# Reordering the start of a graph-network kernel, and wide matmuls for its bias columns

### What is the reference?

```python
h = relu(layernorm(x))                       # per node, eps 1e-5
for l in range(3):                           # first network, three layers
    s = h @ attn_w[l, :256]; t = h @ attn_w[l, 256:]
    score = leaky(s[:, :, None] + t[:, None, :] + attn_b[l], 0.2)
    attn = softmax(where(adj + eye > 0, score, -inf))
    n = layernorm(h + attn @ h) * g1[l] + beta1[l]
    ff = gelu(n @ W1[l] + b1[l]) @ W2[l] + b2[l]
    h = layernorm(n + ff) * g2[l] + beta2[l]
x = x + h
h = relu(layernorm(x))                       # second network
p = h @ W.T
score = leaky(p @ a1 + swap(p @ a2), 0.2)
out = x + elu(softmax(where(adj == 0, -1e9, score)) @ h)
```

### What does the change do?

The first normalisation's statistics and their small arithmetic for groups 1 and 2 are issued at other places (`first_stats`, `first_small`); in window -1 the scores and mask of stage 1 come behind the statistics of stage 0's aggregation, and their maximum behind the normalised rows `yb`. GpSimd's scaling of `g1` comes behind the first group's small arithmetic, and its first product with `yb` behind the low part. ScalarE issues the loads of `g1`, `beta1`, `b2` as rows, of W1 of layer 1 and of W2 of layer 0 after the first group is normalised, and normalises group 1 in step 3 in place of step 0 of window -2. `hidden_bias` multiplies the bias column, broadcast over 128 columns, with W1 in 512-column matmuls (4 in place of 32 one-column ones); VectorE takes the diagonal of each 128 by 128 block. The bias of layer 1 moves from window -1 to window 1, that of layer 2 stays in window 2. The diff, with most context lines left out, and with them the declaration of the new semaphore `b1_sum`:

```diff
--- before.py
+++ after.py
@@ -262,6 +262,7 @@
+        bias_banks = [(psH[0], psH[1]), psG, psG]
         first_adj = [adjin[:], adj1[:], le1[:].bitcast(I32), lpts[:].bitcast(I32)]
...
@@ -485,11 +487,12 @@
                 pe.wait_ge(cols_in, 16 * 2 * L)
-                bank = psH[0] if l < 2 else psG[1]
-                for m in range(MF):
+                if l >= 1:
+                    pe.wait_ge(g_ok, stage(0, l, MF, MG + 1))
+                for h in range(2):
                     for c in range(KD):
-                        last = pe.matmul(bank[:, l * MF + m:l * MF + m + 1], raw1[l][c][:, m * P:(m + 1) * P],
-                                         be1col[:, l, c:c + 1], start=(c == 0), stop=(c == KD - 1))
+                        last = pe.matmul(bias_banks[l][h][:], be1col[:, l, c:c + 1].broadcast_to((P, P)),
+                                         raw1[l][c][:, h * T:(h + 1) * T], start=(c == 0), stop=(c == KD - 1))
                 last.then_inc(b1_ps, 1)
...
@@ -569,9 +572,9 @@
                 if first(it, k) and k == 0:
-                    pe.wait_ge(b1_ok, 2)
-                if first(it, k) and k == 3:
-                    pe.wait_ge(b1_ok, 3)
+                    pe.wait_ge(b1_ok, 1)
+                if first(it, k) and k in (2, 3):
+                    pe.wait_ge(b1_ok, k)
                 if first(it, k) and k == 4:
...
@@ -598,8 +601,6 @@
                         aggregate(pts, xs[(k + 1) % SLOTS], agg_ps)
-                    if step == 2 and first(it, k) and k == -1:
-                        hidden_bias(1)
                     if 0 < step < LAG2 and has(it, k - 1):
...
@@ -634,8 +635,8 @@
                     hidden_bias(0)
-                if first(it, k) and k == 2:
-                    hidden_bias(2)
+                if first(it, k) and k in (1, 2):
+                    hidden_bias(k)
                 if first(it, k) and k == 3:
...
@@ -702,6 +703,8 @@
                                   .broadcast_to((P, L))).then_inc(attn_in, 16)
+            def load_more():
                 for dst, src in ((rows[:, :, 0], g1), (rows[:, :, 1], beta1), (b2row, b2)):
...
@@ -788,7 +791,7 @@
                         kink(lrl, lscol[:, GB:2 * GB]).then_inc(l_kink, 1)
-                    if step == 0 and has(it, k + 3) and layer(k + 3) == 0:
+                    if has(it, k + 3) and layer(k + 3) == 0 and step == (3 if first(it, k) and k == -2 else 0):
                         g = (k + 3) // PER * SLOTS + (k + 3) % PER
...
@@ -823,6 +826,8 @@
+                if first(it, k) and k == -3:
+                    load_more()
                 if first(it, k) and k == -1:
...
@@ -905,8 +910,15 @@
                 dve.wait_ge(b1_ps, l + 1)
-                bank = psH[0] if l < 2 else psG[1]
-                dve.tensor_tensor(b1col[:, l, :], bank[:, l * MF:(l + 1) * MF], b1raw[:, l, :], ALU.add).then_inc(b1_ok, 1)
+                if l >= 1:
+                    dve.wait_ge(b1_sum, l)
+                for m in range(MF):
+                    part = bias_banks[l][m // 4][:, m % 4 * P:(m % 4 + 1) * P]
+                    last = dve.tensor_tensor_reduce((lrl, lv)[m // 4][:, m % 4, :], part, ident[:], 1.0, 0.0, ALU.mult, ALU.add,
+                                                    b1col[:, l, m:m + 1])
+                last.then_inc(b1_sum, 1)
+                dve.wait_ge(b1_sum, l + 1)
+                dve.tensor_tensor(b1col[:, l, :], b1col[:, l, :], b1raw[:, l, :], ALU.add).then_inc(b1_ok, 1)
...
@@ -1008,6 +1020,29 @@
+            def first_stats(it, n):
+                g = n // PER * SLOTS + n % PER
+                if first(it, n):
+                    dve.wait_ge(first_in[g], 16)
+                    if g >= 1:
+                        dve.wait_ge(relu_ok, g)
+                else:
+                    dve.wait_ge(x_in, landed(it, g))
+                stats(xs[g] if first(it, n) else xin, st0, 0, GB).then_inc(p_stats, 1)
+                dve.wait_ge(p_stats, group(it, g, 2, 1))
+                mean_var(st0, mv0).then_inc(p_stats, 1)
+            def first_mask(it, n):
+                g = n // PER * SLOTS + n % PER
+                if first(it, n):
+                    dve.wait_ge(edges_in[g], 16)
+                else:
+                    dve.wait_ge(adj_in, landed(it, g))
+                dve.tensor_tensor(mask0[g % SLOTS][:], first_adj[g] if first(it, n) else adjin[:], neg_eye[:].rearrange("p (a j) -> p a j", a=1)
+                                  .broadcast_to((P, GB, P)), ALU.is_le).then_inc(mask0_ok, 1)
             def window(it, k):
...
@@ -1020,17 +1055,14 @@
                 for step in range(MF):
-                    if step == 0 and has(it, k + 2):
+                    ahead = first(it, k) and k == -1
+                    if step == 0 and has(it, k + 2) and not ahead:
                         score_half(it, k + 2, 0, q - (phase <= 1))
                         score_half(it, k + 2, 1, q - (phase <= 1))
-                    if step == 0 and has(it, k + 2) and layer(k + 2) == 0:
-                        g = (k + 2) // PER * SLOTS + (k + 2) % PER
-                        if first(it, k + 2):
-                            dve.wait_ge(edges_in[g], 16)
-                        else:
-                            dve.wait_ge(adj_in, landed(it, g))
-                        dve.tensor_tensor(mask0[g % SLOTS][:], first_adj[g] if first(it, k + 2) else adjin[:], neg_eye[:].rearrange("p (a j) -> p a j", a=1)
-                                          .broadcast_to((P, GB, P)), ALU.is_le).then_inc(mask0_ok, 1)
+                    if step == 0 and has(it, k + 2) and layer(k + 2) == 0 and not ahead:
+                        first_mask(it, k + 2)
+                    if step == 0 and first(it, k) and k == -2:
+                        first_stats(it, 1)
                     if step == 0 and l1 and phase == 2:
...
@@ -1042,9 +1074,13 @@
                         mean_var(st1, mv1).then_inc(y_ok, 1)
+                    if step == 1 and ahead:
+                        score_half(it, k + 2, 0, q - (phase <= 1))
+                        score_half(it, k + 2, 1, q - (phase <= 1))
+                        first_mask(it, k + 2)
                     if step == 1 and l1 and phase == 1:
                         second_half(it, k, q, 0)
-                    if step == 2 and has(it, k + 2):
+                    if step == 2 and has(it, k + 2) and not ahead:
                         dve.wait_ge(kink_ok, stage(it, k + 2, 1, 1))
...
@@ -1059,6 +1095,9 @@
                         last.then_inc(n_ok, 1)
+                    if step == 2 and ahead:
+                        dve.wait_ge(kink_ok, stage(it, k + 2, 1, 1))
+                        scores_and_max(rl, vv, nmax).then_inc(max_ok, 1)
                     if step == 3 and has(it, k - 1):
...
@@ -1083,17 +1122,8 @@
                         mean_var(st3, mv3).then_inc(l_stats, 1)
-                    if step == 5 and has(it, k + 4) and layer(k + 4) == 0:
-                        g = (k + 4) // PER * SLOTS + (k + 4) % PER
-                        if first(it, k + 4):
-                            dve.wait_ge(first_in[g], 16)
-                            if g >= 1:
-                                dve.wait_ge(relu_ok, g)
-                        else:
-                            dve.wait_ge(x_in, landed(it, g))
-                        stats(xs[g] if first(it, k + 4) else xin, st0, 0, GB).then_inc(p_stats, 1)
-                        dve.wait_ge(p_stats, group(it, g, 2, 1))
-                        mean_var(st0, mv0).then_inc(p_stats, 1)
+                    if step == 5 and has(it, k + 4) and layer(k + 4) == 0 and not (first(it, k) and k in (-3, -2)):
+                        first_stats(it, k + 4)
                     if step == 5 and at_end(it, k):
...
@@ -1113,8 +1143,10 @@
-                if first(it, k) and k in (-2, -1, 2):
-                    hidden_bias(min(k + 2, 2))
+                if first(it, k) and k == -2:
+                    first_stats(it, 2)
+                if first(it, k) and k in (-2, 1, 2):
+                    hidden_bias(max(k, 0))
                 if first(it, k) and k == 3:
...
@@ -1219,10 +1251,12 @@
             pool.tensor_scalar(big_eye[:], ident[:], -BIG, None, ALU.mult).then_inc(eyes, 1)
-            pool.wait_ge(cols_in, 16 * 2 * L)
-            apart(pool)
-            pool.tensor_scalar(g1s[:], g1col[:], WSCALE, None, ALU.mult).then_inc(g1s_ok, 1)
             pool.wait_ge(made, 2)
+            def scale_cols():
+                pool.wait_ge(cols_in, 16 * 2 * L)
+                apart(pool)
+                pool.tensor_scalar(g1s[:], g1col[:], WSCALE, None, ALU.mult).then_inc(g1s_ok, 1)
...
@@ -1266,16 +1300,31 @@
+            def score_const(it, n):
+                pool.wait_ge(score_cols, stage(it, n, 2, 2))
+                apart(pool)
+                pool.tensor_scalar(kcol[:], scol[(n) % SLOTS][:, GB:2 * GB], abk[:, layer(n), 0:1], None,
+                                   ALU.add).then_inc(kcol_ok, 1)
+            def first_small(it, n):
```

(29 more changed lines are left out.)

### What did one profiled run look like?

How to read it: one execution, slowest core, us unless ns; L and a number is a source line. 1 busy time by engine, 2 the same in 40 slices (tenths; PEclk the granted TensorE clock), 3 DMA queues, 4 the chain that set the end, 5 groups by cost and what they waited for, 6 DMA issues and landing times.

```text
span 2465.8 us, 48330 instructions
## 1 busy us (share of the span) xinstructions
PE 2400.0 (97%) x16104; PEld 1695.9 (69%) x16104; DVE 2013.9 (82%) x7199; ACT 2025.9 (82%) x4205; POOL 1674.1 (68%) x1610
## 2 busy tenths in 40 slices
PE   5999999999999999999999999999999999999995
PEld 3666767777677767777677776777767776677764
DVE  6777888788878888878887789878888878888867
ACT  4868788888887888788888788878897879887876
POOL 3546676668776787666866678766785768765774
PEclk9999999999999999999999999999999999999997
DMA  6111221113211232112311132212221113211211
GB/s 194 27 35 40 69 56 23 39 44 82 57 39 23 53 86 52 31 39 57 82 35 40 31 78 69 40 27 57 68 67 25 39 44 82 57 35 27 50 43 63
DMA packets 299385, 129.89 MB, mean 53 GB/s; under 512 B 211072, under 2 KB 297856, under 8 KB 299136
## 3 DMA queue, kind: packets, MB, share of 16 engines
q1 hardware_dynamic: 294640, 122.21, 21.0%
q10 hardware_dynamic: 4496, 4.60, 0.6%
HBM read 59.66 MB, written 16.78 MB: 31 GB/s over the span
## 4 chain that ended last, share of the span: by engine, by line
PE 82%; DVE 6%; ACT 6%; POOL 4%; issue 1%; DMA 0%; ACTq 0%; DVEq 0%; POOLq 0%; SPq 0%
PE psY L558 35%; PE psH L542 30%; PE psG L521 6%; PE psG L542 4%; PE psT L515 2%; PE psT L508 2%; PE psG L623 1%; PE psT L623 1%; ACT psH L753 1%; PE psT L510 1%; ACT ghi L753 1%; ACT rr L731 1%; ACT xs L731 1%; POOL rb L1325 1%; POOL xs L1300 1%
## 5 line engine op out<-in xcount | busy, mean ns | idle before, releaser
L558 PE MATMUL psY<-w2h,ghi 128*128 128x256 f16 x3072 | 838.0, 273 | 8.3 <-DVE rr L953 4.4
L558 PE MATMUL psY<-w2l,ghi 128*128 128x256 f16 x3072 | 837.9, 273 | 0.0
L558 PE MATMUL psY<-w2h,glo 128*128 128x256 f16 x3072 | 837.9, 273 | 0.0
L753 ACT ACTIVATE ghi<-psH,b1col 128x512 f16<-128x512 f32 x672 | 463.9, 690 | 312.4 <-PE psH L542 308.8
L943 DVE TENSOR_TENSOR glo<-psH,ghi 128x512 f16<-128x512 f32 x672 | 458.6, 684 | 253.7 <-ACT psH L753 253.6
L542 PE MATMUL psH<-hth,w1h 128*128 128x512 f16 x1344 | 510.4, 380 | 6.1 <-DMA htl<-nhl 5.9
L542 PE MATMUL psH<-htl,w1h 128*128 128x512 f16 x1344 | 510.3, 380 | 0.0
L542 PE MATMUL psH<-hth,w1l 128*128 128x512 f16 x1344 | 510.1, 380 | 0.0
L753 ACT ACTIVATE psH<-psH,b1col 128x512 f32<-128x512 f32 x672 | 444.9, 662 | 0.0
L558 PEld LDWEIGHTS psY<-w2h,ghi 128*128 128x128 f16 x3072 | 300.7, 98 | 105.0 <-DVE glo L943 8.2
L558 PEld LDWEIGHTS psY<-w2l,ghi 128*128 128x128 f16 x3072 | 300.8, 98 | 94.4
(11 more groups left out here) (190 smaller groups left out, 4716.5 us busy)
## 6 DMA issues: line engine op xcount, KB each, us to landing
x<-in_x_dram SPq DMA_DIRECT2D x32, 512.0 KB, 4.9
out_dram<-ob SPq DMA_DIRECT2D x30, 512.0 KB, 2.9
xin<-in_x_dram SPq DMA_DIRECT2D x28, 512.0 KB, 3.6
adj<-in_adj_dram SPq DMA_DIRECT2D x31, 256.0 KB, 3.3
adjin<-in_adj_dram SPq DMA_DIRECT2D x30, 256.0 KB, 4.0
xs<-in_x_dram SPq DMA_DIRECT2D x4, 512.0 KB, 10.5
x<-in_L_gnn_W_dram SPq DMA_DIRECT2D x4, 512.0 KB, 7.4
hth<-nhl SPq DMA_TRANSPOSE x96, 3.2
```

The source lines that it names most:

```text
L558: last = pe.matmul(psY[b // 2][:, b % 2 * D:(b % 2 + 1) * D], g[:, c, b * P:(b + 1) * P], w[:, l, c, :], start=(c == 0 and n == 0 and b % ...
L753: last = act.activation(dst, bank[:], ACT.Gelu, bias=b1col[:, layer(k), m:m + 1], scale=1.0 / WSCALE)
```

### How long did it take before?

| what | value |
|---|---|
| time, median of 3 runs | 2466.16 us (2466.14 to 7847.97) |
| the profiled execution: its own time, its span | 2467.64 us, 2465.8 us |
| mean granted clock of TensorE | 0.991 |
| TensorE matmuls (PE) busy | 2400.0 us, 97% |
| VectorE (DVE) busy | 2013.9 us, 82% |
| ScalarE (ACT) busy | 2025.9 us, 82% |
| GpSimd (POOL) busy | 1674.1 us, 68% |
| chain that ended last, by engine | PE 82%, DVE 6%, ACT 6%, POOL 4% |

### What did the forecast say?

Bounded by one serial chain before TensorE's first full stage and by TensorE itself after it. 2.5 + 5.3 - 1.7 - 1.0, about 5 us off 2466.16, gave 2461.2 us, range 2456.0 to 2467.0.

### Did it help?

Change in run time: +0.45%.

The changed kernel takes 2476.84 us (median of 6 runs, 2476.25 to 2479.16), the kernel before 2466.04 us beside it. The ratio is 1.0045, with a 95% interval of 1.0032 to 1.0058: 10.8 us slower, 0.45%. The profiled executions took 2476.31 us (span 2474.5) and 2467.64 us (span 2465.8), so the two traces differ by 8.7 us of the 10.8; the trace of before is one of its longer executions.

The account below looks back on a forecast made before the run.

Parts of the forecast that it names:

- A wide bias costs 1.73 us there: In the full stages, a layer's wide bias costs 1.73 us by the later aggregation; the second layer's, moved in, costs 1.7.
- the early aggregation's 3.78 us: In the first stage's chain, 2,048 columns of wide matmuls at 3.78 us replace 6.96 us of one-column matmuls.
- About 1 us goes to the vector engine's extra reads: In the sum for the whole kernel, the vector engine's extra reads take about 1 us off the gain.
- the forecast 1.8 us: At the start, the vector engine reads eight diagonals, about 1.8 us by its 0.29 us rows.
- The third layer gains about 5.3 us: In the full stages, 4.45 us of narrow matmuls, 0.3 for the column and 2.3 of clock loss give way to 1.73.
- The front is 4 to 6 us earlier: Front of the first stage's chain: earlier normalisation, later loads and wide matmuls make it 4 to 6 us earlier.
- I leave 2.5 us of gain: At the start, 2.5 us stay after diagonal reads and the second stage's scores and exponentials ahead of the cast.
- The prediction's own way to the other side: First cast delayed 2 us and two full stages held up 3 us each by diagonal reads, giving about 2470 us.

### Why was the prediction wrong?

The prediction was 2461.2 us, 5 us faster, with 2456 to 2467 as its range. The kernel took 2476.84 us, 10.8 us slower than before. The main cause is the bias of layer 1, which the change moved from the idle start into a stage in which TensorE has no idle time: there it holds up the feed-forward work for 5.77 us, 3.60 us of wide matmuls and 2.17 us of waiting. With this bias alone put back at the start, the kernel took 2470.91 us, 5.9 us of the 10.8 less. The second cause is the new order of the window ahead of the first feed-forward work: the cast of the first stage's rows waits behind the second stage's exponentials. With the old bias part in place, the old order took the time from 2471.99 to 2468.89 us; the two medians stand 6.0 and 2.5 us above the kernel before beside them, so the order is worth 3.5 us there. The start as a whole weighs about as much as the bias: 6.0 us were left with the old bias part. The two parts, 5.9 and 6.0, come to more than 10.8 because the wide form gives back about 1 us elsewhere (2471.99 us with the whole old bias part, 2470.91 with only layer 1 moved back).

Step by step:

- "A wide bias costs 1.73 us there." The layer moved into the full stage was put at 1.7 us and held the feed-forward work up for 5.77. This is the main step that failed, first by a reading of a row. The group of the aggregation says x8 and 128x256, and was taken for 8 matmuls and 2,048 columns. The code issues four matmuls of 256 columns; each fp32 matmul leaves two rows in this profile, as the 16 narrow matmuls of a layer (8 columns, two halves of the sum each; not 32, as the change and the forecast have it) left 32. So 1.73 us was the price of 1,024 columns. Twice that is 3.46 us, and 3.60 us was measured. Two layers were under-priced by 1.9 us each. The same reading made the early aggregation's 3.78 us the price of the wide bias at the start, where 6.29 us was measured against the 6.96 of the narrow form.
- "About 1 us goes to the vector engine's extra reads." The reads themselves take the forecast 1.8 us, though not by the sum given for it (eight rows of 0.29 us add to 2.3): they overlap and start 0.21 us apart. One addition follows. The error is where they were put in the sum. They are not extra work of an engine beside TensorE but a link in TensorE's own path, since its wait for the columns headed the window: 2.17 us of idle time in each of two windows, 4.3 in all. With that wait moved behind 18 matmuls that don't need the columns or their banks, the time fell by 4.6 us to 2472.21.
- "The third layer gains about 5.3 us." The mechanism is right, the size is not. In the profile after, the clock no longer falls to half behind its bias, and the rest of that window takes 3.2 us less than before. But the pause, forecast to shrink by 3.0 us, grew by 1.0, from 4.78 us (120.03 to 124.81) to 5.77. The window is 2.2 us shorter, not 5.3. In other executions of kernels with these pauses the clock falls all the same: with the cast moved ahead the granted clock was 0.77 and 0.80 in the two stretches of 4 us from the end of the first pause on, and a gain of 3.3 us at the start was gone two windows later.
- "The front is 4 to 6 us earlier." It was 0.5 at the first scores, which went to TensorE at 21.98 us in place of 22.48, and 2.0 at the first aggregation (29.76 in place of 31.77). At the first stage's normalised rows it was 0.1 (38.96 in place of 39.04), since VectorE's list now has the second stage's scores and mask ahead of them. The first group is normalised by 13.3 us in place of 16.9, but VectorE's first scores waited for a constant that lands at 16.1 us, and TensorE was held until 22 us by a weight that landed no earlier and by bias matmuls of 6.29 us. An earlier link on one branch of a join gains nothing when another branch ends last.
- "I leave 2.5 us of gain" at the start. The prediction saw that the scores and exponentials now precede the cast, and priced this too low. The cast began at 44.60 us, before the change at 40.97. The low part behind it got faster, 1.22 us in place of 2.47, so that 2.6 us of delay reached the first feed-forward matmul. With nothing changed but the cast ahead of the exponentials, that matmul began at 47.15 us in place of 50.56. A further 1.2 us was lost one window on, where the clock stayed at half for longer: it was 0.59 from 52 to 56 us, where before it was 1.00.

The prediction's own way to the other side, a cast delayed by 2 us and diagonal reads that hold up two full stages by 3 us each, is what happened in kind. Measured were 3.6 us and 2.17 us each, the wide matmuls came on top, and its 2470 us lay outside the stated range.

What stays open: 2.5 us (0 to 4.7 by the interval) remain with the old bias part and the old order, and belong to the moved loads, the moved statistics, ScalarE's later normalisation and GpSimd's moved scaling and wait as a whole. No run joined layer 1's return to the start with the earlier cast. The 1.13 us idle time at 377.9 us is in every trace with wide bias matmuls and in none with narrow ones (0.9 to 1.2 us); nothing in the traces says what releases it.

### What carries over to other kernels?

Setup work that an engine does in its idle start is nearly free, and the same work in a stage where this engine is full costs its whole length plus every wait that comes with it. Here a cheaper form, 3.60 us in place of 4.45, didn't make up for the move. When a result has to go to another engine and come back, put the wait for it just before its first use or the first reuse of its buffer, not at the head of the stage. And before you price an instruction from a group of the profile, count that group's instructions in the code: here an fp32 matmul was two rows.

### What did the runs show of the hardware?

- The same idle time let the clock fall in one trace and not in another. Behind a pause of 3.60 us of wide fp32 matmuls and 2.17 us of waiting the granted clock was 1.00 in the trace of the changed kernel, both times, and in that with layer 1's bias moved back. With the cast first it was 0.77 and 0.80 in the two stretches of 4 us from the first pause's end on, and the time from the bias matmuls to the aggregation was 1.7 us longer at each of the two pauses. Without the 2.17 us it was 1.00 in both traces that lack this wait. The Trainium skill, "TensorE: Matmul & The Clock Gate", section "HAM oscillation — how this bites in real kernels", tells of TensorE being throttled again when it waits between bursts of matmuls; the trace with the cast first agrees, with its 0.77, and the trace of the changed kernel shows such a wait without a fall.
- During 4.45 us of one-column fp32 matmuls, with TensorE busy by the profile all through, the granted clock fell (before the change, 0.83 from 120 to 124 us, 0.50 from 124 to 128), while behind 3.60 us of wide ones it stayed at 1.00 at all four places in the two traces without the 2.17 us of waiting.
- VectorE's subtraction of two SBUF operands of 1,024 elements took 2.47 us while GpSimd multiplied beside it, and 1.22 us once GpSimd waited for its end. The slow one ended at 44.53 us, 1.1 us after GpSimd's product. The Trainium skill, "SBUF — State Buffer", section "SBUF: two separate sides", says that such an operation and a GpSimd one take a shared pair of ports in turn and block each other; the two durations agree with that.
- In the first 25 us the granted clock reads 1.00, but most of the wide bias matmuls' rows follow each other 0.86 us apart there and 0.43 us apart at 100 us. In the trace of before it still reads 1.00 from 32 to 36 us, where the aggregation's eight rows take 3.78 us; at 98 us they take 1.89. The record of the clock and the work do not fit that early, and the spacing of equal instructions is the better sign.
